# Three of eight products with B moved from VectorE to GpSimd in half of the units of a Mamba and mixture-of-experts kernel

## What was changed

In units 0 to 7, for the state pairs 3, 5 and 7 (chunks 6, 7, 10, 11, 14 and 15), GpSimd forms the product of B and xc for both halves in one instruction and writes it straight into the state buffers. Its B rows come by a DMA that spreads them from DRAM over the partitions, where B is now stored beside C, into two buffers laid over tiles that routing uses later. TensorE's broadcast and VectorE's product of these chunks are gone. Their RB buffer takes the decays instead, with the first column of each sequence set to zero by an additional ScalarE instruction, and VectorE scans in place over the state buffer. The decays of such a chunk wait for the scan two chunks before, and those of the others for the last chunk that used the same slot of the ring.

```diff
+PRODUCTS_BY_POOL = (3, 5, 7)
...
+def by_pool(u, p):
+    return 0 <= u < ROUTE_AT[0] and p in PRODUCTS_BY_POOL
+
+POOL_PAIRS = [(u, p) for u in range(UNITS) for p in range(NPAIR) if by_pool(u, p)]
+
+def vector_products(n):
+    return sum(not by_pool(i // NCH, i % NCH // NH) for i in range(n + 1))
...
+            Bq = [prod[:].rearrange("p k j e -> p (k j e)")[:, 0:CW],
+                  onehot[:].bitcast(F32).rearrange("p k j e -> p (k j e)")[:, 0:CW]]
...
+            def decay_before(u, k):
+                n = u * NCH + k
+                if by_pool(u, k // NH):
+                    return n - NH
+                n -= A_RING
+                while n >= 0 and by_pool(n // NCH, n % NCH // NH):
+                    n -= A_RING
+                return n
+
+            def decay_of(u, k):
+                return RB[k % 2][:] if by_pool(u, k // NH) else decay[k % A_RING]
...
(sync: one store for B and C, and the spread rows of B)
-                    sp.dma_start(c_dram[f * NQ:(f + 1) * NQ, :].rearrange("q (n t) -> (q n) t", t=UT),
-                                 csb[NS:2 * NS, :]).then_inc(s_cst, 16)
+                    sp.dma_start(bc_dram[f * 2 * NS:(f + 1) * 2 * NS, :], csb[:]).then_inc(s_cst, 16)
...
+                def b_in(f, p):
+                    if not by_pool(f, p):
+                        return
+                    i = POOL_PAIRS.index((f, p))
+                    sp.wait_ge(s_cst, 16 * (f + 1))
+                    if i >= 2:
+                        sp.wait_ge(s_pb, i - 1)
+                    at = f * 2 * NS + p * NP2
+                    sp.dma_start(Bq[i % 2], bc_dram[at:at + NP2, :].rearrange("n t -> (n t)")
+                                 .partition_broadcast(P)).then_inc(s_bq[i % 2], 16)
...
                     c_in(u, 1)
+                    b_in(u, PRODUCTS_BY_POOL[1])
                     c_in(u, 2)
+                    b_in(u, PRODUCTS_BY_POOL[2])
...
                     c_in(u + 1, 0)
+                    b_in(u + 1, PRODUCTS_BY_POOL[0])
...
(tensor)
                 def broadcast(u, k):
-                    if not has(u):
+                    if not has(u) or by_pool(u, k // NH):
                         return
...
(scalar, decays)
-                    if u > 0 or k >= A_RING:
-                        act.wait_ge(s_scan, u * NCH + k - A_RING + 1)
-                    a = decay[k % A_RING].rearrange("p (s b t) -> p s b t", s=NP2, b=UB)
+                    if decay_before(u, k) >= 0:
+                        act.wait_ge(s_scan, decay_before(u, k) + 1)
+                    a = decay_of(u, k).rearrange("p (s b t) -> p s b t", s=NP2, b=UB)
+                    if by_pool(u, p):
+                        act.activation(a[:, :, :, 0], eps[:].unsqueeze(2).to_broadcast([P, NP2, UB]), ACT.Copy, scale=0.0)
...
(gpsimd)
+                def times_x(u, p):
+                    if not by_pool(u, p):
+                        return
+                    i, n = POOL_PAIRS.index((u, p)), u * NCH + p * NH
+                    for h in range(NH):
+                        pool.wait_ge(s_xc[h], u + 1)
+                    pool.wait_ge(s_bq[i % 2], 16 * (i // 2 + 1))
+                    if n >= H_RING:
+                        pool.wait_ge(s_sum, n + NH - H_RING)
+                    pool.tensor_tensor(state_pair[p % (H_RING // NH)].rearrange("p h (s t) -> p h s t", s=NP2),
+                                       xc[:, u % 2, :, :].unsqueeze(2).to_broadcast([P, NH, NP2, UT]),
+                                       Bq[i % 2].rearrange("p (s t) -> p s t", s=NP2).unsqueeze(1)
+                                       .to_broadcast([P, NH, NP2, UT]), ALU.mult).then_inc(s_pb, 1)
...
                     scatter_some(u, 1)
+                    times_x(u, 3)
                     times_c(u, 2)
                     keep(u - 3)
                     scatter_some(u, 2)
+                    times_x(u, 5)
                     times_c(u, 3)
                     bias_of_norm(nng, nrs, nnm, s_nng, s_nrs, s_nnm, u - 2)
                     scatter_some(u, 3)
                     times_c(u, 4)
                     softplus_sum(u + 1, 0)
                     scatter_some(u, 4)
+                    times_x(u, 7)
                     times_c(u, 5)
...
(vector, chunk)
-                    dve.wait_ge(s_bb, n + 1)
+                    if by_pool(u, k // NH):
+                        dve.wait_ge(s_pb, POOL_PAIRS.index((u, k // NH)) + 1)
+                        dve.wait_ge(s_exp, n + 1)
+                        dve.tensor_tensor_scan(state[k % H_RING], decay_of(u, k), state[k % H_RING],
+                                               0.0, ALU.mult, ALU.add).then_inc(s_scan, 1)
+                        return
+                    dve.wait_ge(s_bb, vector_products(n))
```

More of the change, by code:

```diff
@@ L80, in mamba_moe_kernel @@
     lg_dram = nc.dram_tensor("lg_scratch", (UNITS * P, TPU * NE), F32, kind="Internal").ap()
-    c_dram = nc.dram_tensor("c_scratch", (UNITS * NQ, QN * UT), F32, kind="Internal").ap()
+    bc_dram = nc.dram_tensor("bc_scratch", (UNITS * 2 * NS, UT), F32, kind="Internal").ap()
     te_dram = nc.dram_tensor("te_scratch", (ALL_GROUPS,), I32, kind="Internal").ap()
@@ L278, in mamba_moe_kernel @@
             s_bb, s_bx = msem("s_bb"), msem("s_bx")
+            s_bq, s_pb = [msem(f"s_bq{i}") for i in range(2)], msem("s_pb")
             s_exp, s_scan = msem("s_exp"), msem("s_scan")
@@ L336, in c_in @@
                         sp.wait_ge(s_cm, (n - CQ_RING + 1) * (QN // NP2))
-                    sp.dma_start(Cq[n % CQ_RING], c_dram[n:n + 1, :].rearrange("o c -> (o c)")
+                    at = f * 2 * NS + NS + q * QN
+                    sp.dma_start(Cq[n % CQ_RING], bc_dram[at:at + QN, :].rearrange("n t -> (n t)")
                                  .partition_broadcast(P)).then_inc(s_cq[n % CQ_RING], 16)
+                def b_in(f, p):
[8 more added lines that the diff above has]
+                                 .partition_broadcast(P)).then_inc(s_bq[i % 2], 16)
                 def zero(first, end):
@@ L744, in high_parts @@
                     if f > 1:
-                        act.wait_ge(s_bb, (f - 1) * NCH)
+                        act.wait_ge(s_bb, vector_products((f - 1) * NCH - 1))
                     act.activation(bcs[:, f % 2, :], PA[0:96, :], ACT.Copy).then_inc(s_hi, 1)
@@ L1008, in chunk @@
                                       ALU.mult).then_inc(s_bx, 1)
-                    dve.wait_ge(s_bx, n + 1)
+                    dve.wait_ge(s_bx, vector_products(n))
                     dve.wait_ge(s_exp, n + 1)
```

## The computation

```python
def step(state, inp):
    x_t, d_t, B_t, C_t = inp
    decay = jnp.exp(d_t[..., None] * A)
    state = decay * state + B_t[:, None, :] * x_t[..., None]
    y_t = jnp.einsum('bds,bs->bd', state, C_t) + x_t * Dv
    return (state, y_t)
...
x_conv = silu(_depthwise_causal_conv(x_inner, w_conv, b_conv))
delta, Bm, Cm = jnp.split(x_conv @ W_x.T, [D_INNER, D_INNER + D_STATE], axis=-1)
delta = jax.nn.softplus(delta @ W_dt.T + b_dt)
y = _selective_scan(x_conv, delta, Bm, Cm, A, D) * silu(z)
```

## Baseline

| | |
|---|---|
| median of 3 executions | 1658.21 us (1657.8 to 1660.51) |
| the profiled execution | 1656.25 us |
| its span | 1654.1 us |
| one unit, steady, in the first eight | 61.3 us |
| 280 to 340 us: VectorE busy | 58.76 of 60.00 us |
| 280 to 340 us: GpSimd busy | 40.80 of 60.00 us |
| 280 to 340 us: ScalarE busy | 38.99 of 60.00 us |
| 280 to 340 us: TensorE busy | 53.56 of 60.00 us, granted clock 1.00 |
| 280 to 340 us: DMA share | 0.33 |

### Its profile

The page is one execution under the profiler, slowest core; times in us unless marked ns, Lnnn a source line. Parts: engine busy times, 40 slices in busy tenths (PEclk is TensorE's granted clock), DMA queues, the critical chain, the costliest instruction groups (busy, mean ns, idle before and its releaser), DMA issues. The chain is left out here.

```text
span 1654.1 us, 19941 instructions
## 1 busy us (share of the span) xinstructions
PE 1422.4 (86%) x5560; PEld 811.1 (49%) x5560; DVE 1320.2 (80%) x1926; ACT 861.8 (52%) x1573; POOL 1169.3 (71%) x764
## 2 busy tenths in 40 slices
PE   5989998998998888989989977725999799999996
PEld 2434444434443343434434322315889699966564
DVE  7999999999999999999999999841433365555665
ACT  5647757756756457566566534313434344422444
POOL 1667667666667568998999958867667477777770
PEclk9999999999999899999999979957999899999999
DMA  6232332432432314333233212275767577742331
GB/s 195 103 124 81 135 110 92 134 110 92 135 110 92 115 62 163 121 113 105 78 114 105 80 59 89 88 266 152 203 193 211 143 197 204 203 113 79 106 104 45
DMA packets 172250, 207.80 MB, mean 126 GB/s; under 512 B 17652, under 2 KB 137204, under 8 KB 163700
## 3 DMA queue, kind: packets, MB, share of 16 engines
q1 hardware_dynamic: 150004, 160.89, 30.8%
q0 software_dynamic: 16384, 33.59, 6.9%
q10 hardware_dynamic: 5760, 12.06, 2.1%
HBM read 129.40 MB, written 77.07 MB: 125 GB/s over the span
## 5 line engine op out<-in xcount | busy, mean ns | idle before, releaser
L907 POOL TENSOR_TENSOR ARENA<-ARENA 128x2048 f32<-128x2048 f32 x128 | 580.0, 4532 | 206.2 <-DVE ARENA L1013 204.8
L1013 DVE TENSOR_TENSOR_SCAN ARENA<-ARENA,RB 128x1024 f32<-128x1024 f32 x256 | 585.4, 2287 | 9.3 <-DVE RB L1007 0.5
L514 PE MATMUL Y<-ARENA,idf 128*128 128x512 f32 x1024 | 495.1, 607 | 15.3 <-POOL ARENA L907 15.2
L788 ACT ACTIVATE ARENA<-dl,Aneg 128x510 f32<-128x510 f32 x512 | 337.4, 710 | 227.7 <-DVE ARENA L1013 226.6
L135 POOL DMA_INDIRECT xs_scratch<-stage,IDX x256 | 252.0, 984 | 88.0 <-issue 70.0
L1419 POOL DMA_INDIRECT rows<-ys_scratch,IDX x256 | 244.0, 953 | 98.9 <-issue 81.3
L1007 DVE TENSOR_TENSOR RB<-xc,RB 128x1024 f32<-128x1024 f32 x256 | 309.5, 1209 | 0.0
L514 PEld LDWEIGHTS Y<-ARENA,idf 128*128 128x128 f32 x1024 | 195.1, 194 | 193.6 <-issue 146.9
L495 PE MATMUL RB<-bcs,selb 96*128 96x512 bf16 x512 | 157.7, 390 | 110.5 <-DVE ARENA L1013 106.6
L1479 PE MATMUL PGU<-ARENA,xgT 128*128 x704 | 171.7, 388 | 15.6 <-issue 13.0
L1652 DVE TENSOR_TENSOR hg<-sg,PGU 128x512 f32<-128x512 f32 x88 | 60.6, 688 | 155.8 <-ACT sg L1548 154.4
(11 more groups left out here) (164 smaller groups left out, 1768.9 us busy)
## 6 DMA issues: line engine op xcount, KB each, us to landing
ARENA<-c_scratch SPq DMA_DIRECT2D x64, 1024.0 KB, 4.6
xs_scratch<-zrow SPq DMA_DIRECT2D x88, 256.0 KB, 6.8
xg<-xs_scratch SPq DMA_DIRECT2D x88, 256.0 KB
ys_scratch<-yo SPq DMA_DIRECT2D x88, 256.0 KB
xn_scratch<-xn SPq DMA_DIRECT2D x16, 256.0 KB, 2.4
xn2T_scratch<-xn2T SPq DMA_DIRECT2D x16, 256.0 KB, 2.0
xs_scratch<-stage,IDX POOLq DMA_INDIRECT x256, 2.3
ARENA<-in_gate_upT ACTq DMA_DIRECT2D x1, 4096.0 KB, 16.2
```

The lines of the kernel that those rows point to most:

```text
L514: t = pe.matmul(Y[h][:], idf[:], state[k % H_RING][:, i * UT:(i + 1) * UT], start=False, stop=p == NPAIR - 1 and i == NP2 - 1)
L788: t = act.activation(a[:, i, :, 1:SEQ], dl[:, u % 2, h, :, 1:SEQ], ACT.Exp, scale=Aneg[:, h, n:n + 1])
L907: pool.tensor_tensor(state_pair[p % (H_RING // NH)], state_pair[p % (H_RING // NH)], Cq[n % CQ_RING][:, at_c:at_c + CW].unsqueeze(1).to_br ...
L1013: dve.tensor_tensor_scan(state[k % H_RING], decay[k % A_RING], RB[k % 2][:], 0.0, ALU.mult, ALU.add).then_inc(s_scan, 1)
```

## Expected

VectorE was taken to set the pace in the first eight units, 61.3 us each. Per unit -7.4 + 4.1 + 4.4 + 0.4 = +1.5 us, times eight +12 us: 1670 us, 8 times in 10 between 1652 and 1683.

## Measured

The edit cost 2.7% of the run time.

The changed kernel takes 1703.53 us, the median of four executions (1691.58 to 1709.44), against 1658.01 us before. The ratio is 1.0266, with a 95% interval of 1.0204 to 1.0327: 45 us slower, where +12 us was forecast and 1683 us was the upper end of the range. The profiled execution took 1709.44 us, with a span of 1707.6 us.

The account below looks back on a forecast made before the run.

Parts of the forecast that it names:

- The saving, 7.4 us a unit: VectorE, units 0 to 7: six of sixteen products gone, 1.21 us each with 0.03 us between, 7.4 us less a unit.
- Waits at chunk 8: VectorE before chunk 8: ScalarE's chain from scan 5 takes 10 us against VectorE's 5.7 us; 4.1 us more in the sum.
- Wait for raw: VectorE before chunk 13: decays of chunk 14 wait for scan 12, softplus and raw copy behind them; 4.4 us more a unit.
- 0.4 us around chunks 9 to 11: Around chunks 9 to 11 of each unit: 0.4 us added to the sum.
- that GpSimd and TensorE have room: GpSimd busy some 54 of 61 us, its products ending just before their scans; TensorE has room; no term in the sum.
- The forecast's counterweight: The two waits overlap with miscounted slack: 5 us in place of 9, a unit gains 2.4 us, kernel 1639 us.

## Review

### Why the prediction had the direction right and the size wrong

The main cause of the loss is ScalarE's lead. Decays written to one of two PSUM buffers can be made only once the scan two chunks before has ended, in place of four, and everything behind them in ScalarE's order comes late too. With the six products of a unit left out altogether the kernel took 1637.3 us with the decays up to four chunks early, and 1688.5 us with the same decays at most two early: 51 us for the lead alone. In the kernel before, with all its products, the same later wait cost 61 us. The changed kernel took 1703.5 us, some 15 us (1% by the ratios, 1.0266 against 1.0169) above the one without products and with late decays. That remainder was not taken apart. The traces show one wait that is large only in the changed kernel, 3.19 us a unit before chunk 12, through GpSimd's queue (0.19 us without the products). The kernel without products has in turn 1.1 us a unit more before chunks 7 and 8.

Point by point:

- **The saving, 7.4 us a unit.** VectorE's busy time fell by 6.9 us, so the work was nearly right, but as a gain in time it was not there to be had. With the work simply left out and the lead kept, a unit fell from 61.3 to 58.9 us only, because ScalarE needs 19.7 us from the decays of chunk 8 to raw, and VectorE then waits 3.9 us for raw. With the late decays, leaving the work out took the kernel from 1719.7 us (one execution) to 1688.5 us, 31 us, again about half. The sum gave full credit to an engine that was 98% busy; the chain right behind it was only 4% shorter.
- **Waits at chunk 8, forecast 4.1 us more** (the working gives 10.0 less 5.7, 4.3 us). Measured 3.29 us for RB and 1.67 us for the decays, 4.96 us. The mechanism was as told: Silu and two table loads behind the late decays of chunk 7.
- **Wait for raw, forecast 4.4 us more.** It went from 0.62 to 4.42 us, 3.8 us more, through the late decays of chunk 14, as told: with raw put ahead of them it was 0.35 us. But with the products left out and the decays early VectorE waited 3.9 us for raw too, as it was through its own part sooner. So a wait before raw comes with the saving, late decays or not, and the sum booked the saving in full.
- **0.4 us around chunks 9 to 11.** There was none.
- **The step that failed: that GpSimd and TensorE have room, so that waits through them stand at nothing in the sum.** They were 5.3 us a unit: 3.2 us before chunk 12 and 2.1 us before chunks 2 and 3 and the second gate. The prediction asked only whether GpSimd's products end before the scans that read them; they do (VectorE waits 3.1 us for them, over all 48 scans together). It did not ask what these products wait for and what waits behind them. The product for pair 5 waits 4.6 us for the sum of the buffer that it overwrites, that sum stands in TensorE's order behind the projection of z, which waits for the late Silu, and the product with C, the next sum and the broadcast of chunk 12 stand behind it: 3.19 us more before chunk 12. With GpSimd writing zeros in 1.8 us in place of products in 4.5 us this wait was gone, but the waits before chunk 8 and before raw grew, and a unit took 66.8 in place of 68.2 us.
- **The other 2.1 us, before chunks 2 and 3 and the second gate.** GpSimd's products with C run late past the end of the unit and leave TensorE's sums, and the broadcasts behind them, late there. This is the lead again and not the moved work: they stand behind an instruction that waits for ScalarE's part of the norm of raw, and without the moved products, but with late decays, the wait at the gate was 1.46 us too, in four units of six. In sum the new waits are 4.96 + 3.8 + 3.19 + 2.1 = 14.0 us; less 6.9 us of work and 0.2 us of short gaps between instructions that is the 6.9 us by which the unit grew, and eight units make the 55 us of the profiled execution. The median is 45 us higher.

The forecast's counterweight, that some of the waits might overlap with slack, did not come true. The waits hang together in another way: two chains of the same length hold VectorE up, and taking a wait out of one leaves the other. With softplus and the copy to raw put ahead of the decays of chunk 14, VectorE waited 0.35 us in place of 4.42 us for raw, then 4.42 us for the broadcast of the next unit's chunk 0, and the kernel took 1708.6 us. That second chain runs through GpSimd's product for pair 7, which waits 3.7 us for a sum, and through TensorE at half its clock, about 2.4 of the 4.42 us.

What stays open: how a kernel with GpSimd's products and a lead of four would do. The attempt with all decays in SBUF, 1729.0 us, ran into another limit (below), and one with more PSUM buffers was not tried. Nor was the changed kernel run with TensorE's clock at full, or without the instruction of 0.2 us by which ScalarE sets the first columns to zero.

### What to carry to other kernels

When work leaves a busy engine, look up the second longest chain before crediting the saving: here 59 us of work could bring 24 us. Then follow the buffer that is given up for it. Trading a ring of four for one of two shifts every instruction behind the producer in its queue, and the price is read by letting that queue start at its later release and adding up all that stands ahead of the next thing that another engine waits for. For each moved instruction ask both ways: what does it wait for, and what waits behind it in the queue that it now enters.

### What the runs showed of the hardware

A scan on VectorE with both inputs in SBUF and GpSimd instructions that read SBUF hold each other up here. With the decays in PSUM the scan of 128x1024 over a product in SBUF took 2.26 to 2.29 us in all 48 cases, with GpSimd busy for 54.8 of each 68.2 us beside it. With the decays in SBUF the same scan took 2.26 us at best, 4.40 us in the median and 8.88 us at most, a product with C on GpSimd 6.41 in place of 4.52 us, and a copy of 128x32 2.20 in place of 0.2 us. The lengths are those of taking turns: two scans of 2.26 us and the product of 4.52 us between them make 9.0 us, and the two scans took 8.72 us from the first start to the last end. The Trainium skill, SBUF — State Buffer, section "Who interferes with whom", says that VectorE and GpSimd share a port pair under an exclusive lock, and that a VectorE instruction with two SBUF inputs contends with a GpSimd instruction that reads SBUF; by that rule the changed kernel's decays in PSUM keep its scans clear of GpSimd, and the trace agrees. So the PSUM placement that cost the lead also bought something: of the two, 1703.5 us with late decays is still less than 1729.0 us with early ones in SBUF.

TensorE's clock came down with the waits. From 160 to 520 us the granted clock of the kernel before was 1.00 in every stretch of 60 us; in the changed kernel it was 0.91 to 0.94. After an idle stretch of 1.92 us the same four matmuls took 3.41 us in place of 1.88 us. The length of the idle stretch alone does not tell it: 3.27 us stood idle up to 329.99 us, and the four matmuls at 330.95 us took 1.88 us. How much of the 45 us is this was not measured apart; in one unit it lengthens the chain before chunk 12 by about 1.8 us.
